# Wd loaded in two column halves, the first group's down passes ordered by half, and probabilities transposed one tile later in SyncE's order

**Profiler page.** One profiled execution on the slowest core, in us unless ns is written; L12 is line 12 of the kernel. 1 busy time (PEld: TensorE's weight loads), 2 busy tenths in 40 slices (PEclk: granted clock), 3 DMA queues, 4 the chain that ended last, 5 costly groups with the idle time before them and its releaser, 6 DMA issues.

```text
span 1535.6 us, 24426 instructions; the slowest of 8 cores (1525.3 to 1535.6 us)
## 1 busy us (share of the span) xinstructions
PE 1474.3 (96%) x8681; PEld 676.8 (44%) x8832; DVE 700.3 (46%) x1121; ACT 339.6 (22%) x537; POOL 214.0 (14%) x310
## 2 busy tenths in 40 slices
PE   5997999989999989999999999999999999999997
PEld 2443444434444434444444444444444444444443
DVE  1244655345543445434555255542554435555332
ACT  2442330223201322013310233102330023300110
POOL 4301123112021010230002200022000210011001
PEclk9998999999999999999999999999999999999999
DMA  9999997298663796234452445424562355414411
GB/s 146 209 203 167 145 231 165 58 201 182 150 144 89 207 173 170 76 119 146 149 162 67 134 152 163 126 69 143 168 183 83 76 163 164 150 55 131 154 43 55
DMA packets 108581, 213.98 MB, mean 139 GB/s; under 512 B 57648, under 2 KB 61744, under 8 KB 107440
## 3 DMA queue, kind: packets, MB, share of 16 engines
q1 hardware_dynamic: 84000, 130.09, 28.5%
q0 software_dynamic: 24464, 82.32, 26.8%
HBM read 214.48 MB, written 33.55 MB: 162 GB/s over the span
## 4 chain that ended last, share of the span: by engine, by line
PE 91%; DMA 6%; issue 2%; DVE 1%; POOL 0%; POOLq 0%; ACT 0%; SPq 0%; DVEq 0%; ACTq 0%
PE ps_f L680 40%; PE ps_f L698 21%; PE ps_a L553 13%; PE ps_a L628 7%; PE ps_a L531 7%; DMA ring<-wgu 3%; DMA xT_s<-xT 1%; DMA ring<-wqk_s 1%; PE ps_s L612 1%; PE ps_s L581 1%; DVE hT L1012 0%; DVE pm L990 0%; PE ps_s L643 0%; PE ps_t L594 0%; DVE bn L1067 0%
## 5 line engine op out<-in xcount | busy, mean ns | idle before, releaser
L680 PE MATMUL ps_f<-x1T,ring 128*128 128x512 bf16 x2986 | 679.3, 381 | 21.0 <-DMA ring<-wgu 8.9
L680 PEld LDWEIGHTS ps_f<-x1T,ring 128*128 128x128 bf16 x3072 | 295.4, 98 | 362.2 <-issue 19.2
L698 PE MATMUL ps_f<-wd_s,hT 128*128 128x512 bf16 x1504 | 333.6, 379 | 1.7
L999 DVE SCALAR_TENSOR_TENSOR th<-th,ps_f 128x512 f32<-128x512 f32 x192 | 132.0, 687 | 401.3 <-ACT th L882 401.3
L698 PEld LDWEIGHTS ps_f<-wd_s,hT 128*128 128x128 bf16 x1536 | 150.2, 98 | 180.5
L882 ACT ACTIVATE th<-ps_f 128x512 f32<-128x512 f32 x192 | 114.6, 597 | 408.3 <-PE ps_f L680 408.3
L553 PE MATMUL ps_a<-xT_s,ring 128*128 128x512 bf16 x767 | 175.0, 381 | 4.4 <-DMA ring<-wqk_s 4.3
L1012 DVE TENSOR_TENSOR hT<-th,ps_f 128x512 bf16<-128x512 f32 x192 | 132.0, 688 | 67.3 <-PE ps_f L680 66.1
L1059 DVE SCALAR_TENSOR_TENSOR x<-ps_f,x 128x512 f32<-128x512 f32 x64 | 44.3, 692 | 178.9 <-PE ps_f L698 178.9
L553 PEld LDWEIGHTS ps_a<-xT_s,ring 128*128 128x128 bf16 x768 | 75.4, 98 | 96.2 <-issue 6.7
L819 ACT ACTIVATE vt<-ps_a 128x512 bf16<-128x512 f32 x64 | 38.2, 597 | 354.1 <-PE ps_a L531 354.1
(11 more groups left out here) (57 smaller groups left out, 700.3 us busy)
## 6 DMA issues: line engine op xcount, KB each, us to landing
ring<-wgu_s SPq DMA_DIRECT2D x144, 512.0 KB, 3.8
ring<-wgu POOLq DMA_DIRECT2D x48, 512.0 KB, 9.6
ring<-wqk_s SPq DMA_DIRECT2D x48, 512.0 KB, 3.9
x<-x POOLq DMA_DIRECT2D x32, 512.0 KB, 6.8
y<-x POOLq DMA_DIRECT2D x32, 512.0 KB, 3.0
wgu_s<-ring SPq DMA_DIRECT2D x24, 512.0 KB, 7.7
xT_s<-xT POOLq DMA_DIRECT2D x7, 1024.0 KB, 11.3
wd_s<-wd POOLq DMA_DIRECT2D x12, 512.0 KB, 68.3
```

What stands on the lines that cost most here:

```text
L680: i = tn.matmul(ps_f[:, b:b + 512], w[:, wi * 1024 + k * 128:wi * 1024 + (k + 1) * 128], x1T[:, k * 512:(k + 1) * 512], start=(k == 0), st ...
L698: i = tn.matmul(ps_f[:, b:b + 512], hT[:, m * 512 + l * 128:m * 512 + (l + 1) * 128], wd[:, m * E + half * 512:m * E + (half + 1) * 512], ...
L999: v.scalar_tensor_tensor(t, t, 1.0, ps_f[:, b:b + 512], ALU.add, ALU.mult).then_inc(v_st, 1)
```

**Timings so far.**

| what | value |
|---|---|
| median of 3 runs | 1535.52 us (1531.51 to 1558.87) |
| profiled execution, its own time | 1537.13 us |
| its span, slowest core (core 4) | 1535.6 us; the other cores 1525.3 to 1528.8 us |
| TensorE (PE) busy | 1474.3 us, 96% of the span |
| VectorE (DVE), ScalarE (ACT), GpSimd (POOL) busy | 46%, 22%, 14% |
| cast load of a ring tile (ring<-wgu), 512 KB | median 9.6 us from issue to landing |
| load of a Wd piece (wd_s<-wd), 512 KB | median 68.3 us |
| DMA transpose of probabilities (pT<-pm) | median 2.5 us |

**Computes.**

```python
qkv = x @ W_qkv.T + b_qkv
q, k, v = jnp.split(qkv, 3, axis=-1)
q = q * scaling
...
attn = jax.nn.softmax(jnp.einsum('bhnld,bhnmd->bhnlm', qb, kb), axis=-1)
out = jnp.einsum('bhnlm,bhnmd->bhnld', attn, vb)
...
x = _layernorm(x + out @ W_out.T + b_out)
h = jax.nn.silu(x @ wg.T) * (x @ wu.T)
x = _layernorm(x + h @ wd.T)
```

**Patch.** Wd's load is split into two column halves of six pieces of 512 KB. The first half is issued where Wd was, the second behind group 0's cast loads and the x loads of group 1. In group 0 alone the down passes take the four row tiles of the first half, then those of the second, and VectorE's and GpSimd's order there follows. SyncE issues the transpose of the probabilities one gate/up tile later. x has 8 buffers in place of 7, so a group's four x tiles are loaded together. The two small constants are loaded after the first query/key weights have landed.

```diff
-NX1 = 7
+NX1 = 8
...
+        def down_part(s, i):
+
+            return (i % 4, i // 4) if s == 0 else (i // 2, i % 2)
+
+        def down_no(g, half):
+
+            return 8 * (g // 4) + (4 * half + g if g < 4 else 2 * (g % 4) + half) + 1
+
...
+            sq.wait_ge(d_qk[0], 16)
+            for dst, src in ((bqkvT, bqkvT_in), (ident, ident_in)):
                 sq.dma_start(out=dst[:], in_=src).then_inc(d_const, 16)
 
...
-                c = unit_at(soft_slot, step[2]) if step else None
+                c = unit_at(soft_slot, step[2] - 1) if step else None
                 if c is not None and TDMA <= step[1] + 1 < NS:
                     transpose_p(step[1] + 1, c)
...
-            def load_wd(q):
-                if q >= 10:
-                    g.wait_ge(p_k, QK_NO[1, q - 4])
-                    g.wait_ge(d_kqk[q - 4], 16)
-                g.dma_start(out=wd[:, q * 2048:(q + 1) * 2048],
-                            in_=wd_in[:, q * 2048:(q + 1) * 2048]).then_inc(d_wd, 16)
+            def load_wd(half, q):
+
+                if half == 0 and q == 5:
+                    for c in (6, 7):
+                        g.wait_ge(p_k, QK_NO[1, c])
+                        g.wait_ge(d_kqk[c], 16)
+                dst, src = (t[:, q * 4096:(q + 1) * 4096].rearrange("p (m e) -> p m e", e=E)
+                            [:, :, half * 512:(half + 1) * 512] for t in (wd, wd_in))
+                g.dma_start(out=dst, in_=src).then_inc(d_wd[half], 16)
 
...
-            for q in range(5):
-                load_wd(q)
+            for q in range(3):
+                load_wd(0, q)
             g.wait_ge(d_bout, 16)
             for l in range(4):
                 add_bias(l)
-            for q in range(5, 10):
-                load_wd(q)
+            for q in range(3, 5):
+                load_wd(0, q)
             for l in range(2):
                 rstd1(l)
-            for q in range(10, MCH // 2):
-                load_wd(q)
+            load_wd(0, 5)
             for l in range(2, 4):
                 rstd1(l)
             for j in range(RING, MCH):
                 load_cast(("gu", 0, j))
-            for l in range(3):
+            for l in range(4):
                 load_x(4 + l)
+            for q in range(6):
+                load_wd(1, q)
...
-                            for l in range(3):
+                            for l in range(4):
                                 load_x(4 * a + l)
                         load_cast(tile)
                     if len(casts) <= 4 and a < NS:
-                        for l in range(3):
+                        for l in range(4):
                             load_x(4 * a + l)
                 if a < NS:
-                    for l in range(3):
+                    for l in range(4):
                         add_bias(4 * a + l)
...
+                if s == 0:
+                    rstd1(6)
                 rstd2(4 * s)
                 store_y(4 * s)
                 rstd2(4 * s + 1)
                 store_y(4 * s + 1)
-                if a < NS:
-                    load_x(4 * a + 3)
+                if s == 0:
+                    rstd1(7)
+                elif a < NS:
                     rstd1(4 * a + 2)
-                    add_bias(4 * a + 3)
                 rstd2(4 * s + 2)
                 store_y(4 * s + 2)
-                if a < NS:
+                if 0 < s < NS - 1:
                     rstd1(4 * a + 3)
...
-            def down(s, l):
-                if l == 0:
+            def down(s, i):
+                l, half = down_part(s, i)
+                if i == 0:
                     tn.wait_ge(v_h, MCH * (s + 1) - 1)
-                for half in range(2):
-                    item = ITEMS * s + 2 * MCH + 2 * l + half
-                    wait_bank(item)
-                    b = (item % 3) * 512
-                    for m in range(MCH):
-                        if s == 0 and l == 0 and half == 0 and m == 0:
-                            tn.wait_ge(d_wd, 16 * (MCH // 2))
-                        if l == 0 and half == 0 and m == MCH - 1:
-                            tn.wait_ge(v_h, MCH * (s + 1))
-                        i = tn.matmul(ps_f[:, b:b + 512],
-                                      hT[:, m * 512 + l * 128:m * 512 + (l + 1) * 128],
-                                      wd[:, m * E + half * 512:m * E + (half + 1) * 512],
-                                      start=(m == 0), stop=(m == MCH - 1))
-                    i.then_inc(p_d, 1)
+                if s == 0 and l == 0:
+                    tn.wait_ge(d_wd[half], 16 * 6)
+                item = ITEMS * s + 2 * MCH + i
+                wait_bank(item)
+                b = (item % 3) * 512
+                for m in range(MCH):
+                    if i == 0 and m == MCH - 1:
+                        tn.wait_ge(v_h, MCH * (s + 1))
+                    mm = tn.matmul(ps_f[:, b:b + 512],
+                                   hT[:, m * 512 + l * 128:m * 512 + (l + 1) * 128],
+                                   wd[:, m * E + half * 512:m * E + (half + 1) * 512],
+                                   start=(m == 0), stop=(m == MCH - 1))
+                mm.then_inc(p_d, 1)
 
...
                 down(s, 0)
+                down(s, 1)
                 if a < TDMA:
                     x1_transposes(a, 0)
-                down(s, 1)
+                down(s, 2)
+                down(s, 3)
                 if more:
                     project(a, 2)
                 if a < TDMA:
                     x1_transposes(a, 1)
-                down(s, 2)
+                down(s, 4)
+                down(s, 5)
                 if more:
                     project(a, 3)
                 if a < TDMA:
                     x1_transposes(a, 2)
-                down(s, 3)
+                down(s, 6)
+                down(s, 7)
                 if a < TDMA:
                     x1_transposes(a, 3)
 
...
-                item = ITEMS * (g // 4) + 2 * MCH + 2 * (g % 4) + half
+                item = ITEMS * (g // 4) + 2 * MCH + (down_no(g, half) - 1) % 8
                 b = (item % 3) * 512
                 v.wait_ge(v_nf, g + 1)
-                v.wait_ge(p_d, 2 * g + half + 1)
+                v.wait_ge(p_d, down_no(g, half))
...
+                if s == 0:
+                    norm1(4)
+                    resid2(0, 0)
+                    norm1(5)
+                    for l in range(1, 4):
+                        resid2(l, 0)
+                    resid1(6)
+                    resid2(0, 1)
+                    norm1(6)
+                    stats2(0)
+                    resid2(1, 1)
+                    norm2(0)
+                    stats2(1)
+                    resid1(7)
+                    norm2(1)
+                    resid2(2, 1)
+                    norm1(7)
+                    stats2(2)
+                    resid2(3, 1)
+                    norm2(2)
+                    stats2(3)
+                    continue
...
```

More of the change, by code:

```diff
@@ L203, in sem @@
             return en(nc.semaphore(name))
-        d_const, d_wv, d_wo, d_wd, d_xT = sem("d_const"), sem("d_wv"), sem("d_wo"), sem("d_wd"), sem("d_xT")
+        d_const, d_wv, d_wo, d_xT = sem("d_const"), sem("d_wv"), sem("d_wo"), sem("d_xT")
+        d_wd = [sem("d_wd%d" % i) for i in range(2)]
         d_qk = [sem("d_qk%d" % i) for i in range(NU)]
@@ L309, in _ @@
         def _(sq):
-            for dst, src in ((ident, ident_in), (bqkvT, bqkvT_in)):
+            sq.wait_ge(d_qk[0], 16)
+            for dst, src in ((bqkvT, bqkvT_in), (ident, ident_in)):
                 sq.dma_start(out=dst[:], in_=src).then_inc(d_const, 16)
@@ L384, in load_x @@
             def load_x(gt):
-                if 4 <= gt < NX1:
+                if 4 <= gt < 7:
                     g.wait_ge(p_s, NU + 2 * (gt - 4) + 2)
@@ L1065, in stats2 @@
                     o = half * 512
-                    v.wait_ge(v_r2, 2 * g + half + 1)
+                    v.wait_ge(v_r2, down_no(g, half))
                     v.bn_stats(bn2[:, 12 * b + 6 * half:12 * b + 6 * half + 6],
```

**Effect.** New time over old: 1.0199, so slower.

The changed kernel took 1562.24 us (median of 4 runs, 1558.13 to 1570.19). Its time against the kernel before is 1.0199, with a 95% interval of 1.0168 to 1.023: slower by about 2.0%, 30 us.

The account below looks back on a forecast made before the run. It took TensorE as nearly always busy in late groups, with gains only early, where weights arrive late. 1535.5 - 11 (sixth-tile wait) + 1 (possible wait), other parts zero, rounded to 1525 us; range 1513 to 1537.

Parts of the forecast that it names:

- Issuing the transposes later frees SyncE for one more load: SyncE's order: a later transpose lets one more load go out; taken as zero, plus or minus 5 us.
- the store that the forecast had named: Group 1, SyncE's queue: the transpose's new place stands right behind a store that waits for a cast load.
- the strongest way to the other side: Wd's second half lands late behind x and casts, probabilities wait in groups 1 and 2: 20 us or more, 1545 us.
- 1.7 us of idle time: Late group: TensorE busy 182.31 of 184 us, so what can be gained was said to lie early.
- the 8.9 us wait for the sixth gate/up tile: Group 0: TensorE's largest wait for late weights, its load behind all of Wd in GpSimd's queue; expected to go.
- the 1 us set down for it: Group 0's down passes: allowance of 1 us for a wait on Wd's second half, first needed four passes later.
- The 11 us of this term: Group 0, Wd in halves: 8.9 us of wait plus 2.2 us of slow multiplies behind it, say 11 us gained.
- the sum: Whole kernel: 1535.5 us, less 11 for Wd's halves, plus 1 for a wait, rounded to 1525 us.

**Why the prediction was wrong.**

I forecast 1525 us, with a range up to 1537; the changed kernel took 1562.24 us. One term decided it: with the transposes alone put back the kernel took 1534.98 us, inside the range.

**The main cause: the place of the transposes.** I had taken the later DMA transposes of the probabilities (pT below) as worth zero, plus or minus 5 us. They cost about 27 us: with that one line put back, the changed kernel fell from 1.0199 to 1.0022 of the kernel before, and the waits for pT from 22 us (mean of the cores) to none. The line alone in the kernel before brought 23 us of them. TensorE's granted clock behind the waits adds to this: 0.991 of full in the changed kernel, 0.996 with the line put back (means of the cores).

The step that failed is "Issuing the transposes later frees SyncE for one more load", with zero put down for the rest. I counted what SyncE gains and not what the transpose loses. Three things came together:

1. *Less slack.* TensorE needs the result at the same point as before, and the transpose starts one tile later. In group 4 the first six of the eight transposes had about 15.0 us from issue to use before and 10.2 us after; the seventh had 11.6 us and then 6.8, as only two gate/up tiles are left for it.
2. *The place behind a load.* SyncE's waits for VectorE ahead of the transposes fell from 116.4 to 4.2 us, as the change meant them to. But this wait had set the transpose apart from the load issued ahead of it. Now it goes out within half a microsecond of a 512 KB load in the same queue, and from group 3 on its median landing grew from 2.5 to 4.0 us, up to 9.04. The 9.04 us are more than the 6.8 us left and less than the 11.6 us of before, so by these numbers it took the shorter slack and the slower landing together. With the same late issue but the transpose ahead of the load, the median was 2.5 us again and the time halfway back, 1.0109. The Trainium skill (DMA: Bandwidth & Descriptors, Queues, rings and completion order) states that SyncE's DMAs share one row of rings on the 16 DMA engines, and that each engine takes descriptors in ring order; the two medians agree with it.
3. *Traffic in groups 1 and 2.* There casts and stores run beside the transposes, and the DMA engines are full (share 1.04 from 330 to 343 us). In group 1 landing was as slow before the change (median 6.4 us, longest 15.3; after it 5.9 and 18.7), but slack hid it. In the changed kernel the first one waited behind the store that the forecast had named: the cast load landed at 323.28 us, the store and a load followed, and the transpose went out at 324.57 us. It took 18.70 us to land; TensorE had 8.4 us left for it in place of 15.0 and waited 11.0 us, and the 16 multiplies behind it took 6.09 us in place of 3.45. With the transpose ahead of the load 6.6 of 12.4 us of waits stayed in group 1: that share is most simply the later moment in heavy traffic; no run shows it apart.

I did name late probabilities as the strongest way to the other side, but with Wd's second half beside them and at 20 us in all, for 1545 us. The probabilities alone cost more than that, because they wait in the later groups too (5.3 us). In those I had read 1.7 us of idle time as nothing to gain; there was something to lose.

**The constants.** I took loading the identity and the biases after the first query/key weights as nothing. It cost 7.6 us (1534.98 against 1527.38 us with everything else the same). Issued at 1.06 us, the identity had landed 1.7 us later; issued at 9.31 us, beside 512 KB and 1 MB loads of GpSimd's queue, it took 16.07 us, and TensorE's first queries began at 25.7 us and not at about 15.6. TensorE did not use the identity before 49 us: its program waits for both constants ahead of the first queries. Whether moving that wait would win the time back was not run.

**Wd in halves.** The mechanism was right: the 8.9 us wait for the sixth gate/up tile and the slow multiplies behind it vanished, and the second half came in time, with no wait before any down pass, so the 1 us set down for it was not needed. The 11 us of this term were right too, where they arise: with the transposes and the constants put back, the first down pass of group 0 began 10.4 us sooner than before (mean of the cores). What the sum left out is that group 1 took half of it back, and 5.4 us were left at its first down pass. TensorE came there 10 us sooner to a load of query/key weights that came only 8.6 us sooner (the mean wait grew from 3.2 to 4.9 us). And with the eighth x buffer, taken as nothing, the fourth x tile put a fourth bias add of GpSimd in a row that holds VectorE, and so TensorE (its wait for VectorE there grew from 0.2 to 2.5 us). The net gain was 0.28%, about 4 us, where I had 10. With the fourth add put back to its late place too, the kernel took 1524.5 us, 0.9951 of before, and 8.8 us were left at group 1's first down pass. That 1524.5 us is close to the forecast is luck: it leaves out three parts of the change that I had put at nothing, and by its ratio it is 7.5 us faster than before where the sum gave 10.

**What to carry to other kernels.**

A small, urgent transfer belongs ahead of a large load in a queue, or well apart from it; before moving an issue, compare its issue-to-landing time in the new neighbourhood with what the consumer has left, in the tightest group and not in the mean one. A wait in an issuing engine's order can be useful spacing: removing it moves what follows. And what the first matrix multiply waits for should not be issued beside megabyte loads, and should be only what it uses.

**What the runs showed of the hardware.**

VectorE's multiplication into pm, 0.69 us as a rule, took 6.7 us when it met three GpSimd adds in a row (6.74 in the kernel before, 6.73 with the fourth add put back), and 9.03 us with four (9.25 us together, 2.3 us each as elsewhere): with four it began 0.8 us into the row and ended 0.6 us behind it, instead of slipping in between two adds. The Trainium skill (SBUF — State Buffer, SBUF: two separate sides) says that VectorE and GpSimd share one pair of SBUF ports as an exclusive lock, held for a whole instruction, which a VectorE operation with two SBUF inputs can take too. The traces agree that it is no sharing of speed. That the multiplication did not get in between the adds of a row is more than that page says, and these three durations show it; that the lock is the reason was not tested.
